# The bias of the last five output blocks: from a TensorE matmul to VectorE's eviction

### Which function is being tuned?

```python
pooled = seq_emb.sum(axis=1) / denom              # history of 200 item ids, gathered and averaged
user_rep = pooled @ W_rec.T + b_rec
retrieved = item_embeddings[retrieved_indices].mean(axis=1)
gate = sigmoid(concat([user_rep, retrieved]) @ gate_W.T + gate_b)
fused = gate * user_rep + (1.0 - gate) * retrieved
logits = fused @ proj_W.T + proj_b                # (1024, 512) @ (512, 12500) + (12500,)
```

### What does the change do?

The biases of blocks 20 to 24 no longer go through TensorE. Five more DMAs on SyncE's queue, placed ahead of the load of `w_proj` unit 30, repeat each block's 512 (212) fp32 biases on all 128 partitions, into the place of the gate weights, which are no longer needed. VectorE evicts these blocks with an add, in its own order between two `split_low`; SyncE stores them, behind its loads. ScalarE neither evicts nor stores them.

```diff
+SUM_BLOCKS = tuple(range(NBLK - 5, NBLK))
+PE_BLOCKS = tuple(n for n in range(NBLK) if n not in SUM_BLOCKS)
+BIAS_GROUPS = [PE_BLOCKS[i:i + QUARTERS] for i in range(0, len(PE_BLOCKS), QUARTERS)]
+WIDE_AFTER = {E_UNITS + 30: range(len(SUM_BLOCKS))}
+DVE_STORES = NBLK - 5
...
+        wide_bias = [wgate_sb[:, i, :] for i in range(len(SUM_BLOCKS))]
...
+            def load_wide(which):
...
+                for i in which:
+                    cols = block_cols(SUM_BLOCKS[i])
+                    sp.dma_start(wide_bias[i][:, 0:cols],
+                                 b_wide[:, i * NCOL:i * NCOL + cols].partition_broadcast(P)).then_inc(wide_loaded, 16)
+
+            def store_tail(first, blocks):
+                s = first // 2 % STAGE
+                sp.wait_ge(block_taken, taken_before(first + blocks))
+                sp.wait_ge(block_summed, summed_before(first + blocks))
...
+                    if step in WIDE_AFTER:
+                        load_wide(WIDE_AFTER[step])
                     load_unit(step)
...
+            store_tail(DVE_STORES, 2)
+            for n in range(NBLK - 3, NBLK):
+                store_tail(n, 1)
...
-                take_logits(n)
-                if n >= NBLK - 3:
-                    store(n, 1)
...
+                if n in PE_BLOCKS:
+                    take_logits(n)
...
+            def sum_logits(n):
+                s, half, cols, i = n // 2 % STAGE, n % 2, block_cols(n), SUM_BLOCKS.index(n)
+                dve.wait_ge(unit_used, E_UNITS + (n + 1) * KT // 2)
...
+                nc.vector.tensor_tensor(stage[:, s, half * NCOL:half * NCOL + cols], logits[n % 8][:, 0:cols],
+                                        wide_bias[i][:, 0:cols], ALU.add).then_inc(block_summed, 1)
...
-            for u in range(E_UNITS + PARTS - 1, UNITS):
-                split_low(u)
+            split_low(E_UNITS + PARTS - 1)
+            for n in range(NBLK):
+                if 2 * n + PARTS < W_UNITS:
+                    split_low(E_UNITS + 2 * n + PARTS)
+                if n in SUM_BLOCKS:
+                    sum_logits(n)
+                if 2 * n + PARTS + 1 < W_UNITS:
+                    split_low(E_UNITS + 2 * n + PARTS + 1)
...
-                if n % QUARTERS == QUARTERS // 2 and n + QUARTERS // 2 < NBLK - 1:
-                    add_bias(n + QUARTERS // 2)
+                if bias_group_at(n):
+                    add_bias(bias_group_at(n))
+                if n in SUM_BLOCKS:
+                    wait_bank(n)
...
-                    nc.tensor.matmul(to, mix_high[:, k, :], w_high, start=False, stop=False)
+                    nc.tensor.matmul(to, mix_high[:, k, :], w_high, start=k == 0 and n in SUM_BLOCKS, stop=False)
```

More of the change, by code:

```diff
@@ L57 @@
 LAST_COLS = ITEMS - (NBLK - 1) * NCOL
-BIAS_P, BIAS_N = NBLK, NCOL
+SUM_BLOCKS = tuple(range(NBLK - 5, NBLK))
+PE_BLOCKS = tuple(n for n in range(NBLK) if n not in SUM_BLOCKS)
+BIAS_P, BIAS_N = len(PE_BLOCKS), NCOL
 QUARTERS = 4
 QUARTER = P // QUARTERS
-BIAS_COLS = NBLK // QUARTERS * NCOL + LAST_COLS
+BIAS_GROUPS = [PE_BLOCKS[i:i + QUARTERS] for i in range(0, len(PE_BLOCKS), QUARTERS)]
+BIAS_COLS = len(BIAS_GROUPS) * NCOL
+WIDE_COLS = (len(SUM_BLOCKS) - 1) * NCOL + LAST_COLS
 E_UNITS = HI // 2
@@ L69 @@
 UNITS = E_UNITS + W_UNITS
+EARLY_WIDE = 0
+WIDE_AFTER = {E_UNITS + 30: range(len(SUM_BLOCKS))}
+DVE_STORES = NBLK - 5
 RAW, EXTRA, PARTS = 16, 8, 4
@@ L88 @@
 STORES = [sum(i % STAGE == s for i in list(range(NBLK // 2)) + [NBLK // 2 - 1, NBLK // 2]) for s in range(STAGE)]
-assert NBLK % QUARTERS == 1 and ROWS == P and TILE_IDS <= P and HI % 2 == 0 and TAIL < PARTS
+assert len(PE_BLOCKS) % QUARTERS == 0 and SUM_BLOCKS[-1] == NBLK - 1 and ROWS == P and TILE_IDS <= P and HI % 2 == 0 and TAIL < PARTS
 assert SEQ < RETR_WEIGHT and TOPK < RETR_WEIGHT
@@ L105, in act_fixes, with taken_before, summed_before, bias_group_at @@
     return sum(h <= g for h in ACT_GROUPS)
+def taken_before(n):
+    return sum(b < n for b in PE_BLOCKS)
+def summed_before(n):
+    return sum(b < n for b in SUM_BLOCKS)
 def block_cols(n):
     return NCOL if n < NBLK - 1 else LAST_COLS
+def bias_group_at(n):
+    return next((g for g in BIAS_GROUPS[1:] if g[-1] - QUARTERS - 1 == n), None)
 def raw_slot(u):
@@ L134, in load_order, with build @@
     return units[:GATE_AFTER + 1] + ["gate"] + units[GATE_AFTER + 1:]
-def build(nc, ids, emb, w_rec, b_rec, w_gate, b_gate, w_proj, b_proj, out):
+def build(nc, ids, emb, w_rec, b_rec, w_gate, b_gate, w_proj, b_proj, b_wide, out):
     bias_dram = nc.dram_tensor("bias_dram", (3, BIAS_P * BIAS_N), BF16, kind="Internal").ap()
@@ L280, in build @@
         mix_low_ready = sem("mix_low_ready")
+        wide_loaded = sem("wide_loaded")
+        block_summed = sem("block_summed")
         block_taken = sem("block_taken")
@@ L296, in load_unit @@
                 sp.dma_start(raw_of(u)[:, 0:width(u)], src[:, 0:width(u)]).then_inc(raw_loaded[raw_slot(u)], 16)
+            def load_wide(which):
+                if which.start >= EARLY_WIDE:
+                    sp.wait_ge(gate_done, KT)
+                else:
+                    sp.wait_ge(unit_used, 1)
+                for i in which:
[6 more added lines that the diff above has]
+                sp.wait_ge(block_summed, summed_before(first + blocks))
+                half, cols = first % 2, sum(block_cols(n) for n in range(first, first + blocks))
+                sp.dma_start(out[:, first * NCOL:first * NCOL + cols],
+                             stage[:, s, half * NCOL:half * NCOL + cols]).then_inc(stored[s], 16)
             sp.dma_start(raw_ids[:, :], ids).then_inc(ids_loaded, 16)
@@ L310, in _ @@
                         sp.dma_start(bias_sb[0:BIAS_P, :], b_proj).then_inc(small_loaded, 16)
+            store_tail(DVE_STORES, 2)
+            for n in range(NBLK - 3, NBLK):
+                store_tail(n, 1)
+            for s in range(STAGE):
+                sp.wait_ge(stored[s], 16 * STORES[s])
         @block.gpsimd
@@ L377, in load_bias @@
                 act.wait_ge(bias_stored, 16)
-                whole = bias_dram[:, 0:(NBLK - 1) * NCOL].rearrange("j (n c) -> j n c", c=NCOL)
+                whole = bias_dram.rearrange("j (n c) -> j n c", c=NCOL)
                 for r in range(QUARTERS):
-                    act.dma_start(bias_row[QUARTER * r:QUARTER * r + 3, 0:NBLK // QUARTERS * NCOL],
+                    act.dma_start(bias_row[QUARTER * r:QUARTER * r + 3, :],
                                   whole[:, r::QUARTERS, :]).then_inc(bias_loaded, 16)
-                act.dma_start(bias_row[0:3, NBLK // QUARTERS * NCOL:], bias_dram[:, (NBLK - 1) * NCOL:ITEMS])\
-                    .then_inc(bias_loaded, 16)
             def mix_top(o):
@@ L400, in store @@
                 s = first // 2 % STAGE
-                act.wait_ge(block_taken, first + blocks)
+                act.wait_ge(block_taken, taken_before(first + blocks))
                 half, cols = first % 2, sum(block_cols(n) for n in range(first, first + blocks))
@@ L469, in _ @@
                         split_high(E_UNITS + w)
-                    if w == 2 * n + PARTS and n >= 2 and n % 2 == 0 and n < NBLK - 1:
+                    if w == 2 * n + PARTS and n >= 2 and n % 2 == 0 and n <= DVE_STORES:
                         store(n - 2, 2)
-                take_logits(n)
-                if n >= NBLK - 3:
-                    store(n, 1)
-            for s in range(STAGE):
-                act.wait_ge(stored[s], 16 * STORES[s])
+                if n in PE_BLOCKS:
+                    take_logits(n)
         @block.vector
@@ L581, in split_bias @@
                 nc.vector.tensor_copy(parts[:, 2, :], whole).then_inc(bias_ready, 1)
+            def sum_logits(n):
+                s, half, cols, i = n // 2 % STAGE, n % 2, block_cols(n), SUM_BLOCKS.index(n)
+                dve.wait_ge(unit_used, E_UNITS + (n + 1) * KT // 2)
+                if i == 0 and EARLY_WIDE:
+                    dve.wait_ge(wide_loaded, 16 * EARLY_WIDE)
+                elif i == EARLY_WIDE:
+                    dve.wait_ge(wide_loaded, 16 * len(SUM_BLOCKS))
+                if n // 2 >= STAGE:
+                    dve.wait_ge(stored[s], 16 * (n // 2 // STAGE))
+                nc.vector.tensor_tensor(stage[:, s, half * NCOL:half * NCOL + cols], logits[n % 8][:, 0:cols],
+                                        wide_bias[i][:, 0:cols], ALU.add).then_inc(block_summed, 1)
             dve.wait_ge(ramps_ready, 1)
@@ L713, in sum_retr, with wait_bank, add_bias @@
                 sum_part(u, 1, low).then_inc(unit_used, 1)
[L715 to L725, removed]
+            def wait_bank(n):
+                if n >= len(logits):
+                    if n - len(logits) in PE_BLOCKS:
+                        pe.wait_ge(block_taken, taken_before(n - len(logits) + 1))
+                    else:
+                        pe.wait_ge(block_summed, summed_before(n - len(logits) + 1))
+            def add_bias(group):
+                g = BIAS_GROUPS.index(group)
```

(22 more changed lines are left out.)

### Where does the old version spend its time?

One profiled execution on the slowest core, in us unless ns is written; L12 is line 12 of the kernel. 1 busy time (PEld: TensorE's weight loads), 2 busy tenths in 40 slices (PEclk: granted clock), 3 DMA queues, 4 the chain that ended last, 5 costly groups with the idle time before them and its releaser, 6 DMA issues.

```text
span 202.2 us, 3009 instructions; the slowest of 8 cores (201.6 to 202.2 us)
## 1 busy us (share of the span) xinstructions
PE 195.3 (97%) x1120; PEld 156.9 (78%) x1120; DVE 161.2 (80%) x215; ACT 157.3 (78%) x215; POOL 1.4 (1%) x9
## 2 busy tenths in 40 slices
PE   7988899999999999999999999999999999999993
PEld 2376778788888888888888899878788787878883
DVE  5999988988899877787777515787888889887970
ACT  4999989977777777768787256588989898898961
POOL 2000000000000000000000000000000000000000
PEclk9999999999999999999999999999999999999999
DMA  2999999999999999999999999999999999999733
GB/s 40 302 326 279 353 323 287 339 336 330 334 319 323 304 344 327 333 310 326 321 337 318 342 339 328 329 302 332 326 325 336 314 298 306 287 311 335 285 120 119
DMA packets 17207, 61.38 MB, mean 304 GB/s; under 512 B 2172, under 2 KB 2831, under 8 KB 16936
## 3 DMA queue, kind: packets, MB, share of 16 engines
q1 hardware_dynamic: 15006, 54.63, 85.5%
q10 hardware_dynamic: 2186, 6.55, 8.3%
HBM read 54.70 MB, written 6.48 MB: 303 GB/s over the span
## 4 chain that ended last, share of the span: by engine, by line
PE 86%; DVE 9%; issue 1%; DMA 1%; ACT 0%; DVEq 0%
PE psum L700 44%; PE psum L821 12%; PE psum L825 11%; PE psum L822 11%; DVE lo_word L535 4%; DVE hi_word L525 3%; PE psum L804 2%; PE psum L798 2%; PE psum L787 2%; PE psum L689 2%; DVE lo_word L551 2%; PE psum L724 1%; DMA raw_ids<-ids 1%; DVE item L501 0%; PE psum L793 0%
## 5 line engine op out<-in xcount | busy, mean ns | idle before, releaser
L569 DVE TENSOR_TENSOR low<-raw,high 128x1024 fp32r<-128x1024 f32 x81 | 98.7, 1220 | 6.8 <-ACT high L367 5.8
L367 ACT ACTIVATE high<-raw 128x1024 fp32r<-128x1024 f32 x81 | 85.8, 1059 | 23.1 <-PE psum L700 17.5
L700 PE MATMUL psum<-high,weight 128*128 128x512 f32 x196 | 53.0, 390 | 0.2 <-DVE weight L556 0.2
L700 PE MATMUL psum<-low,weight 128*128 128x512 f32 x196 | 52.7, 389 | 0.0
L700 PEld LDWEIGHTS psum<-high,weight 128*128 128x128 f32 x196 | 36.6, 188 | 8.2 <-ACT counts L336 0.7
L700 PEld LDWEIGHTS psum<-low,weight 128*128 128x128 f32 x196 | 36.8, 188 | 7.7
L821 PE MATMUL psum<-high,weight 128*128 128x512 f32 (+1 forms) x100 | 39.2, 392 | 0.0
L825 PE MATMUL psum<-high,weight 128*128 128x512 f32 (+1 forms) x100 | 38.5, 385 | 0.0
L822 PE MATMUL psum<-low,weight 128*128 128x512 f32 (+1 forms) x100 | 38.5, 385 | 0.0
L563 DVE CAST weight<-counts 128x256 fp32r<-128x256 uint8 x47 | 13.6, 290 | 13.2 <-ACT high L367 13.0
L569 DVE TENSOR_TENSOR low<-raw_extra,high 128x1024 fp32r<-128x1024 f32 (+1 forms) x18 | 20.7, 1154 | 3.5 <-ACT high L367 3.2
(11 more groups left out here) (67 smaller groups left out, 81.9 us busy)
## 6 DMA issues: line engine op xcount, KB each, us to landing
raw<-emb SPq DMA_DIRECT2D x49, 512.0 KB, 16.4
raw<-w_proj SPq DMA_DIRECT2D x32, 512.0 KB, 20.4
raw_extra<-w_proj SPq DMA_DIRECT2D x16, 512.0 KB, 18.5
logits<-stage ACTq DMA_DIRECT2D x11, 512.0 KB, 9.1
wgate_sb<-w_gate SPq DMA_DIRECT2D x1, 2048.0 KB, 20.1
wrec_sb<-w_rec SPq DMA_DIRECT2D x1, 1024.0 KB, 22.4
logits<-stage ACTq DMA_DIRECT2D x2, 256.0 KB, 2.5
raw_extra<-w_proj SPq DMA_DIRECT2D x2, 212.0 KB, 21.6
```

The costliest lines, as they stand in the source:

```text
L367: nc.scalar.activation(high[:, u % PARTS, 0:width(u)], raw_of(u)[:, 0:width(u)], ACT.Copy).then_inc(high_ready, 1)
L569: nc.vector.tensor_tensor(low[:, u % PARTS, 0:width(u)], raw_of(u)[:, 0:width(u)], high[:, u % PARTS, 0:width(u)].bitcast(F32), ALU.subtract)\
L700: last = nc.tensor.matmul(to, weight[:, u % PARTS, t, which, :], part[:, u % PARTS, t * HID:(t + 1) * HID], start=tile == 0 and part is hi ...
```

### How long did it take before?

| What | Before |
|---|---|
| median of 3 runs | 204.06 us (204.0 to 204.37) |
| the profiled execution, its time | 203.96 us |
| its span on the slowest core | 202.2 us (cores: 201.6 to 202.2) |
| busy share of the span: TensorE matmul, VectorE, ScalarE | 97%, 80%, 78% |
| 150 to 160 us: TensorE, VectorE, ScalarE busy; DMA share, rate | 10.00, 9.04, 8.95 us; 0.98, 299 GB/s |
| 170 to 180 us: the same | 10.00, 8.56, 8.86 us; 1.02, 331 GB/s |
| 180 to 190 us: the same | 10.00, 8.26, 8.69 us; 0.93, 312 GB/s |
| mean of one `split_high` on ScalarE, one `split_low` on VectorE | 1.058 us, 1.225 us |
| eviction of a block on ScalarE, 512 columns and 212 columns | 0.580 us, 0.348 us |
| `split_low` of 424 columns on VectorE | 0.595 us |
| granted TensorE clock, 130 us to the end | 1.00 of 2.4 GHz |

### What was expected?

TensorE was taken to set the end, DMA engines close behind. A 3.7 us load delay less 1.4 to 2.2 us of room gave 1.5 to 2.3 us, softened to a 1.1 us loss: 205.2 us, range 203.3 to 206.6.

### Did it help?

Slower: a run takes 2.8% more time than it did.

The changed kernel takes 209.82 us (209.45 to 210.41, 5 runs) against 204.06 us: ratio 1.0278, 95% interval 1.026 to 1.0295. It is 5.8 us slower.

A forecast was written before the change was run, and what follows sets the result against it.

The forecast's parts named there:

- the mechanism (late loads): At the kernel's end: added bias copies make units 30 to 49 land later, so TensorE starts unit 47 1.5 to 2.3 us later.
- the delay: Load queue ahead of unit 30: 1.16 MB of bias copies at 312 GB/s make units 30 to 49 land 3.7 us later.
- The room: Unit 47, near the end: landing at 191.5 to 192.3 us leaves 1.4 to 2.2 us to its old start on TensorE.
- The sum: Unit 47 on TensorE: 3.7 us delay less its room, start 1.5 to 2.3 us later, the 0.6 us won included.
- Some engines drain early, which should soften this: DMA engines, last loads: some finish early and reduce the delay's effect, so the net loss was taken as 1.1 us.
- The bias group's 0.6 us: TensorE, last blocks: removing five bias matmuls wins about 0.6 us (1.06 us against 0.45 for two steady steps), swallowed by the wait.
- VectorE's adds and SyncE's stores: Last five blocks: 0.7 us adds fall in VectorE's waits; the final add and moved store cost 0.1 us more at most.
- The way to the other side: Broadcast reads one row, engines have slack between packets: delay under 1.5 us, time 203.5 us; faster by over 0.2% had 0.34.

### Why was the prediction wrong?

The forecast was 205.2 us, range 203.3 to 206.6, slower, with a chance of only 0.55 on slower; measured was 209.82. The direction and the mechanism (late loads) were right, the size was not.

**Main cause.** The DMAs that repeat the bias on all partitions stand in the queue of the weight loads and push those back until TensorE runs dry. Put alone into the kernel before, they made it 1.8% slower (ratio 1.0179, the whole change 1.0278), with the same late loads as the whole change: unit 47, the last full one, landed at 197.4 and 197.2 us, 191.0 before. The whole change without them, in which VectorE adds other data in place of the biases, took 204.39 us against 204.15 for the kernel before, timed beside it. The 1% by which the whole change is slower than the DMAs alone needs them too; how it comes about is open.

**The step that failed: the delay.** It was put at 3.7 us, as 1.16 MB at 312 GB/s, the rate of all traffic of the core. At unit 47 it was 6.2 us, at unit 31, the second load behind the DMAs, 7.4 as counted from unit 29, the last ahead of them. Two queues share that rate. The kernel before, DMA queues from 140 to 160 us (packets, MB, share of the engines):

```profile
q1 hardware_dynamic: 1271, 4.62, 76.7%
q10 hardware_dynamic: 491, 1.81, 23.0%
```

SyncE's loads (q1) move 4.62 MB in 20 us, 231 GB/s, and ScalarE's stores (q10) the rest. At that rate 1.16 MB are 5.0 us; extra loads of the same size in 4 KB rows cost 6.0 us, the repeating DMAs 8.4 us alone and 7.4 us in the changed kernel, by the landings of the units on either side of them in one traced execution each. Part of the rest may be the packets: one of 2 KB kept a DMA engine 0.13 us, one of 4 KB 0.21 us, so half the packet took more than half the time. All packets of the five DMAs together kept each of the 16 engines busy for 5.0 us; with 77% of the engines' time for this queue that is 6.5 us, an estimate (4.3 and 5.6 us for the rows of 4 KB). In the Trainium skill, page "DMA: Bandwidth & Descriptors", section "Queues, rings and completion order", a DMA engine deals turns to the queues that have work, packet by packet. The two rows agree with it in so far as both queues moved data in the same 20 us; how the turns were dealt no run here shows.

**The room was sized about right.** Unit 47 was given 1.4 to 2.2 us to spare. With a landing 6.2 us later that leaves 4.0 to 4.8 us; in the traced execution TensorE ended 3.9 us later on the mean of the cores, and their mean span grew by 4.1 us.

**The slowest core was left out.** The sum was made for one core. Before, TensorE paced all eight and their spans agreed within 0.6 us; once loads pace them, the spans run from 202.8 to 208.0 us, and the slowest, 2.0 us above the mean, sets the time (2.5 us above it over all five executions).

**"Some engines drain early, which should soften this" was wrong.** For it the loss was taken as 1.1 us where the sum gave 1.5 to 2.3; without it the forecast would have been 205.6 to 206.4 us, still too low. A load can be used when the slowest of its 16 DMA engines has delivered. For unit 31 that was 4.6 us after the ninth engine of the 16 was done before, and 6.7 us in the changed kernel. The Trainium skill, page "DMA: Bandwidth & Descriptors", section "Why a DMA increments its semaphore by 16 and not by 1", says that only the full count of 16 means landed; the trace agrees, with 16 increments spread over those microseconds, and ScalarE, which waits for the full count, took unit 47 0.02 us after the last of them on all eight cores of the changed kernel.

**The bias group's 0.6 us was real, and swallowed.** As forecast, the wait for loads ate it. Without the five DMAs TensorE ended 0.6 us earlier on seven of eight cores, and the mean span of the cores over all executions fell by 0.4 us; but in nine of the ten executions one core or more still had a span of 202.4 to 202.8 us; in the traced one it was a late load on one core and a slow last store on another.

**VectorE's adds and SyncE's stores** were forecast to be harmless, and with the loads on time nearly were: all of the change but the five DMAs had ratio 1.0010 (1.0000 to 1.0019), with the gain on TensorE in it. With late loads no run tried them alone. The sizes were right: an add of 512 columns took 0.68 us (forecast 0.7), the last of 212 columns 0.38 us (0.37), and the last store was issued 0.49 us after TensorE's end on most cores instead of 0.41 (forecast: 0.1 us more at most).

**The way to the other side**, a delay under 1.5 us because every descriptor reads the same row, did not come: biases repeated in DRAM beforehand, in rows of their own, gave 209.80 us, the same as one row read 128 times. Nor was there slack between packets: the 16 engines were busy 0.99 of the time from 140 to 160 us with the repeating DMAs, 1.00 before.

### What carries over to other kernels?

Price an added DMA at least by the rate of the queue that it stands in (5.0 us here, of 6.2 measured at unit 47), not by the traffic of the core, and follow it to the last load of that queue: 1.16 MB, under 2% of the traffic, cost 5.8 us here because unit 47 landed, on average, only 1.4 us before ScalarE took it. An engine without idle time doesn't mean that there is room elsewhere; compare landing and use of the last units first. When the pace moves from an engine that runs alike on all cores to the loads, look at the slowest core beside the mean: here it pulled 2.0 us away.

### What did the hardware show that was not expected?

- The 16 DMA engines are far apart: in the kernel before, the slowest delivered unit 47 on average 4.5 us after the ninth of them had.
- The last packet of the instruction queue can fall into a kernel's last store. On all five cores where it did (one without the five DMAs, two with the whole change, two with rows of their own), the store of 106 KB took 2.8 to 3.6 us to land, with its last increment 0.8 to 1.3 us behind the others, against 1.8 to 2.3 us before. The mark is the late increment: with the five DMAs alone two cores had stores of 2.9 us without such a packet, their last increment at most 0.3 us behind. The Trainium skill, page "Runtime: NRT & Kernel Launch", section "Instruction fetch mechanics", says that an engine's program comes in blocks of 16 KB over a DMA queue of its own; the traces agree, with nine such packets per core. Why the last of them comes later in the changed kernels is open.
